# Graph network step with layer norm: the scaling of node rows by ScalarE activations

**Trace summary.** The page is one execution under the profiler, slowest core; times in us unless marked ns, Lnnn a source line. Parts: engine busy times, 40 slices in busy tenths (PEclk is TensorE's granted clock), DMA queues, the critical chain, the costliest instruction groups (busy, mean ns, idle before and its releaser), DMA issues.

```text
span 1161.5 us, 27882 instructions
## 1 busy us (share of the span) xinstructions
PE 1097.6 (94%) x6730; PEld 839.7 (72%) x6730; DVE 1003.6 (86%) x3410; ACT 580.3 (50%) x1275; POOL 766.0 (66%) x795
## 2 busy tenths in 40 slices
PE   1779999999999999999999999999999999999982
PEld 1457777777777777777777777777777777777762
DVE  5548988989999989999999999998999999999884
ACT  0145555555555555555555555555555555555531
POOL 6777777777777776776776766766766767764000
PEclk9899999999999999999999999999999999999997
DMA  6259988988888888888888888888888888888661
GB/s 177 69 140 258 256 244 263 262 242 264 253 245 262 247 251 257 245 248 259 248 244 251 257 251 249 253 254 245 254 258 239 256 258 244 254 255 241 190 174 58
DMA packets 276445, 272.23 MB, mean 234 GB/s; under 512 B 35325, under 2 KB 201239, under 8 KB 276415
## 3 DMA queue, kind: packets, MB, share of 16 engines
q1 hardware_dynamic: 197469, 194.17, 58.0%
q0 software_dynamic: 25088, 51.43, 15.2%
q10 hardware_dynamic: 53858, 26.29, 8.1%
HBM read 194.28 MB, written 77.48 MB: 234 GB/s over the span
## 4 chain that ended last, share of the span: by engine, by line
PE 91%; DVE 4%; ACT 1%; DMA 1%; issue 1%; POOL 1%; SPq 0%; ACTq 0%; DVEq 0%; POOLq 0%
PE pZn L639 15%; PE pHn L626 14%; PE pHn L623 14%; PE pM L607 8%; PE pAU L616 7%; PE pXdH L601 7%; PE pXdH L603 7%; PE pXn L595 7%; PE pZn L637 4%; PE pXs L586 4%; PE pXdH L586 4%; DVE stats L995 1%; DMA xd<-in_x_dram,gi 1%; DVE on L1010 1%; DVE on L991 1%
## 5 line engine op out<-in xcount | busy, mean ns | idle before, releaser
L440 POOL DMA_INDIRECT xs<-in_x_dram,gi x392 | 387.4, 988 | 177.1 <-issue 113.9
L440 POOL DMA_INDIRECT xd<-in_x_dram,gi x392 | 374.1, 954 | 119.6 <-issue 115.6
L626 PEld LDWEIGHTS pHn<-lm,agw 128*128 128x128 f32 x1568 | 205.9, 192 | 93.7 <-issue 93.7
L1010 DVE TENSOR_SCALAR on<-on,mv,rstd 128x128 f32<-128x128 f32 x784 | 221.0, 363 | 7.1
L639 PEld LDWEIGHTS pZn<-u,hn 128*128 128x128 f32 x1568 | 206.0, 192 | 7.2
L707 ACT ACTIVATE h<-h,b1c 128x512 f32<-128x512 f32 x98 | 70.8, 722 | 278.3 <-DVE h L959 278.3
L626 PE MATMUL pHn<-lm,agw 128*128 128x128 f32 x1568 | 206.6, 275 | 0.0
L639 PE MATMUL pZn<-u,hn 128*128 128x128 f32 x1568 | 206.6, 275 | 0.0
L623 PE MATMUL pHn<-xnT,u1a 128*128 128x512 f32 x392 | 200.6, 594 | 0.0
L991 DVE TENSOR_TENSOR on<-pZn,xn 128x512 f32<-128x512 f32 x196 | 135.1, 689 | 52.6 <-PE pZn L639 41.9
L731 ACT ACTIVATE hn<-pHn,c1c 128x512 f32<-128x512 f32 x196 | 134.8, 688 | 87.0 <-PE pHn L626 83.7
(11 more groups left out here) (104 smaller groups left out, 1139.9 us busy)
## 6 DMA issues: line engine op xcount, KB each, us to landing
agw<-agu_d SPq DMA_DIRECT2D x784, 64.5 KB
xn<-in_x_dram SPq DMA_DIRECT2D x98, 512.0 KB
out_dram<-on SPq DMA_DIRECT2D x97, 512.0 KB
agu_d<-agu ACTq DMA_DIRECT2D x98, 258.0 KB
wb<-ws_d SPq DMA_DIRECT2D x98, 256.0 KB
mk<-mask_d SPq DMA_DIRECT2D x98, 128.0 KB
xs<-in_x_dram,gi POOLq DMA_INDIRECT x392
xd<-in_x_dram,gi POOLq DMA_INDIRECT x392
```

The costliest lines, as they stand in the source:

```text
L440: pool.indirect_dma_start(rows[:, u, j, :], None, x[:, :], bass.IndirectOffsetOnAxis(ap=gi[:, u, k, j:j + 1], axis=0)).then_inc(gathered[u ...
L626: last = nc.tensor.matmul(pHn[:, :].rearrange("p (g j q) -> p j g q", j=G, q=P // G)[:, j], agw[:, u, b * G + j, 0:D], lm[:, b * G + j, :] ...
L1010: last = nc.vector.tensor_scalar(z[:, g, :], z[:, g, :], mv[:, b, g, 0:1], rstd[:, b, g:g + 1], ALU.subtract, ALU.mult)
```

**Starting point.**

| what | value |
| --- | --- |
| time, median of 3 runs | 1163.25 us (1161.76 to 1163.85) |
| profiled execution: time / span | 1163.21 us / 1161.5 us |
| TensorE busy | 1097.6 us (94%) |
| VectorE busy | 1003.6 us (86%) |
| ScalarE busy | 580.3 us (50%) |
| GpSimd busy | 766.0 us (66%) |
| chain that ended last | TensorE 91%, VectorE 4%, ScalarE 1%, DMA 1% |
| row scaling on VectorE, 784 operations | 221.0 us, mean 363 ns |

**Task.**

```python
msg = relu(concat([h[src], h[dst], w[:, None]], 1) @ W1 + b1) @ W2 + b2
agg = segment_max(msg, dst, n)                    # zero where a node has no edge
upd = relu(concat([h, agg], 1) @ U1 + c1) @ U2 + c2
y   = h + upd
out = (y - mean(y)) / sqrt(var(y) + 1e-5)         # per row
```

**Change tried.** VectorE no longer scales the rows. Per block it makes the reciprocal of the standard deviation as before and one more small operation, offset = -mean * rstd (128 x 4). ScalarE then scales each of the block's four groups by an activation, Identity(rstd * z + offset), with scale and bias per partition, in place. In ScalarE's order, block 1 of the node tile of the step before comes behind the copy of the edges' shares and ahead of the biased maximum; block 0 comes at the end of a step.

```diff
 # ScalarE
+            def normalise(i, u, b):
+                act.wait_ge(offset_ok, 2 * (R * i + u) + b + 1)
+                for g in range(G):
+                    z = on[:, u, b * G + g, :]
+                    last = nc.scalar.activation(z, z, ACT.Identity, bias=offset[:, b, g:g + 1],
+                                                scale=rstd[:, b, g:g + 1])
+                last.then_inc(norm_ok, 1)
...
                     share_rows(*edge_past)
+                if real(*node_past):
+                    normalise(*node_past, 1)
                 if real(i, u):
                     biased_max(i, u)
...
                 if real(*node_next):
                     node_rows_T(*node_next, 0)
+                if real(*node):
+                    normalise(*node, 0)
...
             root(*at(0, 0, STEPS - 1), 1)
+            normalise(*at(0, 0, STEPS - 1), 1)
 # VectorE
-            def normalise(i, u, b):
-                z = on[:, u, b * G:(b + 1) * G, :]
+            def scales(i, u, b):
                 n = 2 * (R * i + u) + b
                 dve.wait_ge(std_ok, n + 1)
                 nc.vector.reciprocal(rstd[:, b, :], std[:, b, :]).then_inc(rstd_ok, 1)
                 dve.wait_ge(rstd_ok, n + 1)
-                for g in range(G):
-                    last = nc.vector.tensor_scalar(z[:, g, :], z[:, g, :], mv[:, b, g, 0:1], rstd[:, b, g:g + 1],
-                                                   ALU.subtract, ALU.mult)
-                last.then_inc(norm_ok, 1)
+                nc.vector.scalar_tensor_tensor(out=offset[:, b, :], in0=mv[:, b, :, 0], scalar=-1.0,
+                                               in1=rstd[:, b, :], op0=ALU.mult, op1=ALU.mult).then_inc(offset_ok, 1)
...
-                    normalise(*node, 0)
+                    scales(*node, 0)
...
-                    normalise(*node, 1)
+                    scales(*node, 1)
```

More of the change, by code:

```diff
@@ L139, in build @@
         rstd = sb("rstd", [P, 2, G])
+        offset = sb("offset", [P, 2, G])
         late_i = sb("late_i", [P, 1], i32)
@@ L205, in build @@
         rstd_ok = sem("rstd_ok")
+        offset_ok = sem("offset_ok")
         norm_ok = sem("norm_ok")
```

**Estimate beforehand.** The prediction took TensorE as the limit in the steady part and VectorE as busier than TensorE in the last 60 us. Its sum was 1163.25 + 9 - 5 = about 1167 us, between 1156 and 1186.

**Outcome.** Run time went up by 1.9%.

The kernel became slower: 1184.49 us (1184.29 to 1186.73, four runs) against 1162.63 us of the kernel before in the same comparison, a ratio of 1.0192 (95% interval 1.0174 to 1.0209). The profiled span went from 1161.5 to 1182.9 us. VectorE is busy for 839.5 us instead of 1003.6, ScalarE for 860.5 instead of 580.3.

A forecast was written before the change was run, and what follows sets the result against it.

The forecast's parts named there:

- VectorE's relief: Steady part: the VectorE time taken away, two times 1.1 us a step of about 11 us, is worth nothing by itself.
- block 0's four activations: End of a step on ScalarE: they fall into the 2.8 us ahead of the edge relu and cost nothing.
- The price of an activation: ScalarE, scaling: 128 columns take about 0.30 us, interpolated from 512-wide and 4-wide activations; four take 1.2 us.
- The slack: Steady step, second relu ahead of TensorE's weight load: it ends 0.35 us later, of which 0.25 us is free.
- the 9 us of my sum: Steady part: the second relu's lateness stalls TensorE 0.1 us a step, over 92 steps plus 9 us.
- The gain at the end, 5 us: Last 60 us, no edges left: eight blocks save VectorE 7 us in all, counted as 5 us.

**Why the forecast had the direction and missed the sizes.**

**The main cause.** The kernel is slower because the four scaling activations of block 1 stand ahead of the second relu of a step (block 1's `hn`, which TensorE needs for the node update) in ScalarE's fixed order and take 1.55 us there, more than the idle time around them. TensorE, which the kernel before kept busy without a gap, then waits for that relu in each step: 0.243 us a step over 92 steps, 22.4 us. The rest of TensorE's step keeps its distances: counted from the start of the edges' shares' product, the transposes ahead of the wait start after 4.62 us in both kernels, the product behind it after 5.06 us before, and after 5.26 and 5.35 us in two steps of the changed kernel. With the same activations put ahead of the copy of the edges' shares the kernel took 1160.46 us; with a constant in place of the scale per partition, which leaves out the multiplication by the inverse deviation and shortens the four to 1.18 us, 1160.28 us in the old place. The changed kernel takes 1184.49, the one before 1162.2 to 1162.6.

**That VectorE's relief is worth nothing in the steady part: right.** VectorE fell from 199.79 to 162.40 us of a 220 us stretch, and most of what it left became waits for TensorE (over the whole span 151.3 instead of 52.6 us ahead of the residual, 68.1 instead of 6.3 ahead of the running maximum). In the kernel with block 1 moved ahead, where nothing else stands in the way, the steady step is 10.970 us against 10.985: 1.4 us over the run. TensorE sets the step.

**That block 0's four activations cost nothing: right.** They go into the idle time ahead of the relu of the edges' tile, of which 0.88 us is left. With block 0 put back on VectorE the kernel took 1190.22 us, so the loss did not shrink; and with block 1's moved ahead, 1160.46 us, it was gone though block 0's stood where they were.

**The price of an activation: too small.** I interpolated 0.30 us from activations that read a bias per partition, but the new ones read a scale per partition as well. With the scale as a constant the distance is 0.295 us, so the interpolation was right for what it was taken from; with both it is 0.387 us. The four take 1.55, not 1.2. The Trainium skill, page ScalarE: Activation LUTs, section What ACT_TABLE_LOAD costs, states about 280 ns and 0.833 ns a column with a bias per partition, about 93 ns more for each further such operand, and an overlap of 93 ns from one activation to the next; an estimate from these figures is 480 ns for one of 128 columns with two operands, starting 387 ns apart. The trace agrees: 489 ns, 387 ns apart.

**The slack: also too small.** I counted 0.25 us that the relu may be late, from the start of the weight load less 0.06 us for the release. But the load of these weights need not run ahead of its product. These rows of the kernel before show the product of the edges' shares and the first product behind the relu:

```profile
606.75 1.05 PE L616 MATMUL pAU<-u1b,aggb 128*128 128x128 f32 x8
...
611.81 0.38 PE L637 MATMUL pZn<-c,ones 128*128 128x512 bf16 x1
```

and this row shows the latter product in the kernel after, where it starts together with its weight load:

```profile
611.36 0.39 PE L639 MATMUL pZn<-c,ones 128*128 128x512 bf16 x1
```

In the kernel before the relu ended at 611.39 and the product started 0.42 us later; in the kernel after the gap is 0.05 us in the median step. So 0.37 us were free. Measured from the start of the shares' product to the end of the relu, the kernel after takes 5.21 us (606.10 to 611.31; 5.29 in the next step) against 4.64 before: 0.57 to 0.65 us late, less 0.37 that were free, leaves 0.20 to 0.28, and the step grew by 0.243.

The two errors worked against each other. With the measured 1.55 us for the four and the assumed 0.25 us of slack, the same sum is 0.45 us a step, 41 us, and about 1200 us in all. At the 0.30 us that I assumed for one, TensorE would not have waited at all, as the run with the constant scale shows: the 9 us of my sum were the difference of a delay and a slack that were both wrong, and the measured 22.4 us are that of the right ones.

**The gain at the end, 5 us: wrong, it is nothing.** I took VectorE's busy time for the limit of the last four steps and counted all eight scalings there as time won, 7 us, of which I kept 5. VectorE's share did fall, from 23.42 of 26.74 us in three of these steps to 17.99 of 25.98, but the period of a step went only from 8.91 to 8.66 us. Of a step's two scalings, only block 0's lay on the chain that ended last, as one period of it in the kernel before shows:

```profile
1119.62 0.39 PE pZn L637
...
1123.98 1.11 DVE on L1010 x4
...
1128.53 0.39 PE pZn L637
```

Behind block 1's, VectorE waited 0.69 us for TensorE. With the scaling gone, the residual waits for TensorE each time; three of the kernel after:

```profile
1150.81 0.69 DVE L1006 TENSOR_TENSOR on<-pZn,xn 128x512 f32<-128x512 f32 x1 [1.64 <-PE pZn L641]
...
1154.62 0.69 DVE L1006 TENSOR_TENSOR on<-pZn,xn 128x512 f32<-128x512 f32 x1 [0.61 <-PE pZn L641]
...
1159.46 0.69 DVE L1006 TENSOR_TENSOR on<-pZn,xn 128x512 f32<-128x512 f32 x1 [1.64 <-PE pZn L641]
```

The next limit, the round from TensorE's products over VectorE's residual and statistics and ScalarE's root, copy and relu back to TensorE, lay only 0.25 us behind. And the last block of all pays: from its residual to the end of its scaling it is 4.50 us (1163.28 to 1167.78) instead of 3.76 (1142.66 to 1146.42), for the offset and the longer activations are now in its way. The end as a whole went from 45.15 to 45.39 us.

So the forecast of 1167 us, of which 9 were loss and 5 gain, should have read 22 and none. That the range up to 1186 held the time is in part luck: with the right price alone the sum would have left it at about 1200, and the slack, larger than I read it, brought the time back.

**What to carry to other kernels.**

Ahead of work that is put into an engine's fixed order, read the slack of what stands behind it (the idle time in between, and from the end of the next operation that the limiting engine needs to the start of its user), and take the price from an operation with the same operands. An engine busy for half of the span can still cost the limiting one time in each step; then look for another place in its order before giving up the change, as one move here was worth 24 us. Relief of an engine is worth at most the distance to the next limit, here 0.25 us a step at the end.

**What the runs showed of the hardware.**

- A scale read per partition adds 93 ns to an activation of 128 x 128 that already reads a bias so: 489 against 396 ns.
- A result of ScalarE released TensorE after 0.05 us when TensorE was waiting, in the median step.
- In the profiled execution of the kernel before TensorE was granted 0.50 of full speed (1.2 GHz) between 46 and 50 us, in those of the three experiments and the changed kernel a mean of 0.73 to 0.86; in all five TensorE had waited 2.3 to 2.5 us for ScalarE shortly before. Two matmuls of 128 x 512 took 2.08 us there instead of the 1.12 of the kernel with block 1 moved, and the first five steps 44.66 instead of 42.80 us. This 1.9 us is as large as the advantage of 1.7 to 1.9 us that the moved block and the constant scale have over the kernel before. The advantage stays among executions of like mean clock, though: of those with a mean granted clock of 0.991 or more, the kernel before took 1161.76 us (median of 13 out of 19), the one with the moved block 1160.30 (7 out of 10) and the one with the constant scale 1159.83 (7 out of 10). That these 1.5 to 1.9 us come from VectorE's relief is not shown.
